# Field interactions of a recommendation tower: shared last tiles, moved transposes, a last layer on four column groups

**Profile.** The page is one execution under the profiler, slowest core; times in us unless marked ns, Lnnn a source line. Parts: engine busy times, 40 slices in busy tenths (PEclk is TensorE's granted clock), DMA queues, the critical chain, the costliest instruction groups (busy, mean ns, idle before and its releaser), DMA issues.

```text
span 240.1 us, 2982 instructions
## 1 busy us (share of the span) xinstructions
PE 230.3 (96%) x1200; PEld 87.7 (37%) x1200; DVE 165.7 (69%) x185; ACT 36.1 (15%) x53; POOL 100.1 (42%) x108
## 2 busy tenths in 40 slices
PE   0799999999999999999999999999999999999996
PEld 0466643333333333433333333333332333333441
DVE  0799757776777878798788698788687777860000
ACT  2000451400400040001300003000000400000223
POOL 0777777777777777777777600000000000000000
PEclk9999999999999999999999999999999999999999
DMA  6999998111111111111111100000000000000000
GB/s 169 383 382 389 383 385 277 30 25 30 27 27 30 22 27 30 27 27 23 29 27 29 27 3 0 0 3 0 0 0 3 0 0 0 3 0 0 1 0 0
DMA packets 8928, 16.92 MB, mean 70 GB/s; under 512 B 2610, under 2 KB 3394, under 8 KB 8915
## 3 DMA queue, kind: packets, MB, share of 16 engines
q1 hardware_dynamic: 5298, 13.16, 15.3%
q0 software_dynamic: 3328, 3.41, 6.7%
q10 hardware_dynamic: 288, 0.17, 0.2%
HBM read 16.73 MB, written 0.00 MB: 70 GB/s over the span
## 4 chain that ended last, share of the span: by engine, by line
PE 96%; DMA 2%; ACT 0%; DVE 0%; ACTq 0%; issue 0%
PE u_ps L342 49%; PE z_ps L362 24%; PE u_ps L316 7%; PE u_ps L370 6%; PE t_ps L327 3%; PE u_ps L402 3%; PE t_ps L316 3%; DMA consts_sb<-in_consts 2%; PE t_ps L408 1%; PE z_ps L359 0%; ACT y L266 0%; DVE prod L282 0%; ACTq L221 0%
## 5 line engine op out<-in xcount | busy, mean ns | idle before, releaser
L304 DVE TENSOR_TENSOR prod<-u_ps,e_pair 128x1024 f32<-128x1024 f32 x112 | 130.3, 1218 | 32.4 <-PE u_ps L342 29.0
L342 PE MATMUL u_ps<-e_pair,w 64*128 64x512 f32 x496 | 121.0, 607 | 0.0
L214 POOL DMA_INDIRECT rows<-in_tbl,idx x104 | 99.9, 960 | 36.7 <-issue 31.4
L342 PEld LDWEIGHTS u_ps<-e_pair,w 64*128 64x128 f32 x496 | 46.3, 186 | 66.4 <-issue 40.5
L362 PE MATMUL z_ps<-prod,consts_sb 128*32 128x512 f32 x496 | 59.8, 598 | 0.0
L362 PEld LDWEIGHTS z_ps<-prod,consts_sb 128*32 128x32 f32 x496 | 12.8, 109 | 42.3 <-issue 26.4
L232 ACT COPY e_pair<-t_ps 128x512 f32<-128x512 f32 x14 | 8.2, 585 | 117.6 <-PE t_ps L327 113.6
L282 DVE TENSOR_SCALAR prod<-rows,consts_sb 128x512 f32<-128x512 int32 x48 | 20.7, 495 | 6.8 <-DMA consts_sb<-in_consts 6.2
L316 PE MATMUL u_ps<-prod,h 128*64 128x512 f32 x64 | 16.3, 660 | 7.6 <-DVE prod L282 7.6
L316 PEld LDWEIGHTS u_ps<-prod,h 128*64 128x64 f32 x64 | 9.5, 152 | 13.5 <-DMA h<-in_hot 7.6
L370 PE MATMUL u_ps<-z,w_sb 128*128 128x512 f32 x32 | 14.3, 599 | 0.0
(11 more groups left out here) (19 smaller groups left out, 25.8 us busy)
## 6 DMA issues: line engine op xcount, KB each, us to landing
w<-in_kp SPq DMA_DIRECT2D x15, 512.0 KB, 15.5
rows<-in_tbl,idx POOLq DMA_INDIRECT x104, 2.5
rows<-in_hot_ids SPq DMA_DIRECT2D x6, 256.0 KB, 6.1
h<-in_hot SPq DMA_DIRECT2D x3, 512.0 KB, 6.8
w_sb<-in_w SPq DMA_DIRECT2D x1, 1024.0 KB, 18.6
w<-in_kp SPq DMA_DIRECT2D x2, 256.0 KB, 9.1
w_sb<-in_w SPq DMA_DIRECT2D x1, 512.0 KB, 17.9
consts_sb<-in_consts ACTq DMA_DIRECT2D x1, 100.0 KB, 5.8
```

The costliest lines, as they stand in the source:

```text
L214: nc.gpsimd.indirect_dma_start(out=rows[:, k % ROW_SLOTS, t, c % 2, :], out_offset=None, in_=tables[order[c]], in_offset=bass.IndirectOffs ...
L304: nc.vector.tensor_tensor(made, have, e_pair[:, j:j + 1, :].broadcast_to([P, 2, B]), ALU.mult).then_inc(prod_done, 1)
L342: last = nc.tensor.matmul(u_ps[:, m % U_SLOTS, side, :], w[own, m, :], e_pair[own, c // 2, :], start=True, stop=True)
```

**Starting point.**

| what | value |
|---|---|
| median of 3 runs | 242.5 us (241.92 to 242.67) |
| the profiled execution | 242.0 us, its span 240.1 us |
| TensorE matmul busy | 230.3 us (96%) |
| VectorE busy | 165.7 us (69%) |
| ScalarE busy | 36.1 us (15%) |
| gathers on GpSimd | 104 of 960 ns mean |
| share of TensorE in the chain of waits | 96% |
| of it products, line 342 / sums, line 362 | 49% / 24% |
| of it transposes, line 327 / last layer, line 408 | 3% / 1% |

**Reference program.**

```python
e = jnp.stack([tbl_0[ids[:, 0]], ..., tbl_31[ids[:, 31]]], axis=1)     # 512 x 32 x 64
row, col = np.triu_indices(32, k=1)
z = jnp.einsum('bni,oni,bno->bn', e[:, row], kernel, e[:, col])         # 512 x 496
h = jnp.concatenate([z, dense_ctx], axis=1)                             # 512 x 512
h = jnp.maximum(h @ W_top1 + b_top1, 0.0)                               # 512 x 512
h = jnp.maximum(h @ W_top2 + b_top2, 0.0)                               # 512 x 256
y = h @ W_top3                                                          # 512 x 1
```

**Change tried.** A quad is two blocks, four fields, named by p = k // 2. The unit that was left alone in each quad now shares a tile ("last") with that of the next quad, one on each row group, so that there are 124 tiles and not 128. For this `mixed` holds other fields in quads with even p, and its buffers are held until the shared tile is done. The transposes move from before tile FIRST[k] - 2 to a place between a burst of products and its sums; those of block 3 stand ahead of tile 0, and those of blocks 7 and 8 after tile FIRST[k] - 2. The last layer multiplies each 128 samples on its own column group, with 31 columns of zeros beside the weights, and the output is copied as 128 columns of 128 partitions, of which four are stored.

```diff
+def mixed_fields(p):
+    a, b, c, d = range(4 * p, 4 * p + 4)
+    return ((a, c), (a, d)) if p % 2 else ((b, c), (b, d))
 def tile_units(k, j):
-    if j == "single":
-        return [(1, 2 * k - 1, (2 * k - 2, 2 * k + 1))]
+    p = k // 2
+    if j == "last":
+        return [(0, 4 * (p - 1), mixed_fields(p - 1)[1]), (1, 4 * p + 1, mixed_fields(p)[1])]
     if j == "cross":
-        return [(0, 2 * k, (2 * k - 2, 2 * k - 1)), (1, 2 * k + 1, (2 * k - 2, 2 * k))]
+        return [(0, 2 * k, (2 * k - 2, 2 * k - 1)), (1, 2 * k + 1, mixed_fields(p)[0])]
...
-TILES = [(k, j) for k in range(NK) for j in list(range(k // 2 * 2)) + ["cross", "single"] * (k % 2)]
+TILES = [(k, j) for k in range(NK)
+         for j in list(range(k // 2 * 2)) + ["cross"] * (k % 2) + ["last"] * (k % 4 == 3)]
...
 for _k in range(HOT_BLOCKS, NK):
-    PE_AHEAD[FIRST[_k] - LEAD].append(("transpose", _k))
-    ACT_AHEAD[FIRST[_k] - LEAD].append(("whole", _k))
+    _m = FIRST[_k] - 2 if _k in (7, 8) else FIRST[_k] // BURST * BURST - 1
+    if _m < 0:
+        PE_AHEAD[0].append(("transpose", _k))
+    else:
+        PE_BETWEEN[_m].append(("transpose", _k))
+    ACT_AHEAD[_m + 1].append(("whole", _k))
     if _k % 2 == 1:
-        ACT_AHEAD[FIRST[_k] - LEAD].append(("mixed", _k // 2))
+        ACT_AHEAD[_m + 1].append(("mixed", _k // 2))
...
-                    act.wait_ge(prod_done, FIRST[k - 3])
-                nc.scalar.copy(mixed[0:D, p % 2, :, :], e_pair[0:D, k - 1:k, :].broadcast_to([D, 2, B]))
+                    act.wait_ge(prod_done, FIRST[k - 3 if p % 2 else k - 1])
+                one = slice(0, D) if p % 2 else slice(D, P)
+                nc.scalar.copy(mixed[0:D, p % 2, :, :], e_pair[one, k - 1:k, :].broadcast_to([D, 2, B]))
...
-            nc.scalar.copy(y[:], t_ps[0:1, :]).then_inc(y_done, 1)
+            nc.scalar.copy(y[:], t_ps[:, 0:P]).then_inc(y_done, 1)
...
-                if j == "single":
-                    dve.wait_ge(mixed_done, k // 2 + 1)
-                    nc.vector.tensor_tensor(made[:, 1, :], have[:, 1, :], mixed[:, k // 2 % 2, 1, :],
-                                            ALU.mult).then_inc(prod_done, 1)
+                if j == "last":
+                    nc.vector.tensor_tensor(made, have, mixed[:, :, 1, :], ALU.mult).then_inc(prod_done, 1)
...
                 multiply(m)
+                for _, n in PE_BETWEEN[m]:
+                    transpose_fields(n)
                 sum_units(at, STOPS[m])
...
-                last = nc.tensor.matmul(t_ps[0:1, :], w3_sb[:, n:n + 1], h2[:, n, :],
-                                        start=n == 0, stop=n == H2 // P - 1)
+                for q in range(GROUPS):
+                    last = nc.tensor.matmul(t_ps[GROUP * q:GROUP * (q + 1), 0:P], w3_sb[:, n, :],
+                                            h2[:, n, q * P:(q + 1) * P],
+                                            start=n == 0, stop=n == H2 // P - 1)
...
+    w3 = np.zeros((P, H2 // P, GROUP), np.float32)
+    w3[:, :, 0] = given["W_top3"].reshape(H2 // P, P).T
```

More of the change, by code:

```diff
@@ L69 @@
 BANK_FULL = [next(m for m in range(NT) if STOPS[m] >= BANK_UNITS * (q + 1)) for q in range(BANKS - 1)]
-LEAD = 2
 PE_AHEAD = [[] for _ in range(NT + 1)]
+PE_BETWEEN = [[] for _ in range(NT + 1)]
 ACT_AHEAD = [[] for _ in range(NT + 1)]
@@ L115, in tower @@
         w2_sb = sb("w2_sb", [P, H1 // P, H2])
-        w3_sb = sb("w3_sb", [P, H2 // P])
+        w3_sb = sb("w3_sb", [P, H2 // P, GROUP])
         b1_sb = sb("b1_sb", [P, H1 // P])
@@ L120, in tower @@
         h2 = sb("h2", [P, H2 // P, B])
-        y = sb("y", [1, B])
+        y = sb("y", [P, P])
         ident_sb, ones_sb = consts_sb[:, 0:P], consts_sb[:, P:P + 2 * GROUP]
@@ L199, in _ @@
             sp.wait_ge(y_done, 1)
-            sp.dma_start(out, y[:]).then_inc(stored, 16)
+            sp.dma_start(out, y[0:P:GROUP, :]).then_inc(stored, 16)
             sp.wait_ge(stored, 16)
@@ L477 @@
         "b2": np.ascontiguousarray(given["b_top2"].reshape(H2 // P, P).T),
-        "w3": np.ascontiguousarray(given["W_top3"].reshape(H2 // P, P).T),
+        "w3": w3,
         "dense_t": np.ascontiguousarray(given["dense_ctx"].T),
@@ L486 @@
           for n, a in arrays.items()}
-    out = nc.dram_tensor("out_y", (1, B), mybir.dt.float32, kind="ExternalOutput").ap()
+    out = nc.dram_tensor("out_y", (GROUPS, P), mybir.dt.float32, kind="ExternalOutput").ap()
     tables = {c: ap.pop(f"tbl_{c}") for c in order[HOT:]}
```

**Outcome.** Faster: a run takes 1.5% less time than it did.

The change takes 238.23 us (238.0 to 239.07, 4 runs) against 242.21 us (241.78 to 242.67, 4 runs) for the kernel before: a ratio of 0.9845, 95% interval 0.9822 to 0.9867. That is 4.0 us less. The profiled execution has a span of 236.3 us, 3.8 us less than the 240.1 us of before.

A forecast was written before the change was run, and what follows sets the result against it. TensorE, 96% busy, was taken to bound the kernel from the first product tile to the end. Terms of -3.4, -1.6, +0.7 and -0.8 us summed to -5.1 us, giving 237.4 us, between 236.3 and 238.6 us.

The forecast's parts named there:

- the shared tile: Product bursts: a single costs a whole tile of 0.86 us; eight singles become four shared tiles, -3.4 us.
- The splits: Product bursts cut by transposes: ten of thirteen before, only blocks 7 and 8 after; eight fewer at 0.20 us, -1.6 us.
- The wait of block 3: Before tile 0: block 3's transpose needs the bank ScalarE is still copying, +0.7 us.
- The step that failed: Early blocks: each gather lands some 2 us before its earlier transpose; otherwise five or six waits would give 243.5 us.
- The forecast's rate of gathers: Gathers take some 10 us a block, eight of 0.96 us with 0.3 us between, from about 6 us on.
- The last layer: Kernel's end: second half shrinks from about 0.9 to perhaps 0.4 us, smaller copy saves about 0.3 us; -0.8 us.

**Why the prediction was right in direction and 1.1 us too hopeful.**

The forecast was 237.4 us, between 236.3 and 238.6 us, and 5.1 us less than before; measured was 238.23 us, 4.0 us less. The direction was right and the time lies in the range, but one step of the argument failed and one term was mis-sized.

**The main cause of the gain is the shared tile.** Where one field ran alone on half of TensorE's rows, it cost a whole tile; eight such tiles became four. The forecast was 4 x 0.86 = 3.4 us. With the shared tiles alone (transposes and last layer as before) the stretch from the end of the look-up, the first part of the kernel, which the change leaves alone, to the last layer fell from 205.34 to 201.85 us, 3.49 us, one split of a burst included, and the kernel took 238.67 us against 241.64 us, a ratio of 0.987 (0.9822 to 0.9918).

**The splits were sized right.** A split is a burst of products cut in two by transposes. The forecast was eight splits fewer at 0.20 us, 1.6 us, and with the tiles 5.0 us. That stretch took 202.79 us in the change; less its two new waits, 0.77 and 1.71 us, it would take 200.31 us, 5.03 us less than before: 3.49 us with the shared tiles alone and 1.54 us for the other seven splits, 0.22 us each. With block 5's wait gone (weights held back) it took 201.10 us, block 3's 0.77 us included, which agrees to 0.02 us. The Trainium skill, "TensorEngine Tiling (Array Packing)", Key Properties, says that changing the tiling mode drains the engine; the trace fits this, as a burst cut in two by transposes takes 3.83 us of products and a whole one 3.63 us, though no run here tells a drain from another fixed cost.

**The wait of block 3 was sized right**: 0.7 us forecast, 0.77 us in the profile.

**The step that failed is that the gathers would land some 2 us ahead of every earlier transpose.** For every other block the rows were there, block 4's 3.2 us and block 6's 5.3 us ahead, but not for block 5, whose transposes now stand three tiles ahead of its first tile instead of two, and ahead of a group of sums. TensorE was ready for them at 40.03 us and began at 41.74 us, 1.71 us later. The forecast's rate of gathers, 10 us a block from 6 us on, was right: it puts the last one of block 5 near 36 us, and it was issued at 35.64 us. But 2 us to spare at 40 us leave some 2 us for the landing, near the 2.5 us that is the median of all gathers, and this one took 6.05 us, because the weights for the later tiles were still arriving (366 GB/s of DMA between 34 and 36 us). When those weights were held back, gathers of that time landed in 2.4 us. The Trainium skill, "DMA: Bandwidth & Descriptors", Queues, rings and completion order, says that each DMA engine takes packets in turn from the queues that have work for it; that fits a gather that is slow only while the weights stream. In the kernel before, the gathers were as slow there (5.4 to 6.0 us, the last of block 5 landing at 41.6 us), but TensorE asked only at 43.14 us, so no wait showed the risk, and the median of 2.5 us hid it.

With the waits of block 3 and block 5, moving the transposes cost 0.77 + 1.71 us and saved 1.54 us in the profiled execution: with the transposes alone put back, the same stretch took 201.85 us against 202.79 us for the change, 0.94 us less.

**The last layer was also mis-sized, by its store.** The forecast was 0.8 us less. The matmuls and the copy did become 0.88 us shorter (2.51 to 1.63 us), but the output now leaves from four partitions instead of one, and the store took 0.53 us longer from its issue to the end (1.53 to 2.06 us). What remains is 0.35 us. In all three other profiles with the new store this stretch, from last layer to end, is 3.65 to 3.72 us (3.69 us in the change); with the old one it is 4.04 us (the kernel before) and 4.10 us (shared tiles alone).

So the spans add up: -5.03 us for tiles and splits, +0.77 and +1.71 us for the two waits, -0.35 us at the end and -0.90 us from a look-up that ended earlier in the profiled execution come to -3.80 us, as measured.

The last of these is luck of the one execution, and no effect of the change that could be found. The end of the look-up lay between 29.82 and 31.39 us in six profiles with the same look-up code. It also interacts with the wait of block 5: TensorE asks for its rows 10.2 us after the look-up, while with the weights arriving they landed at 41.6, 41.7 and 41.8 us in the three profiles that show it, with look-ups that ended at 30.72, 29.82 and 30.10 us. So an early look-up is given back there. The kernel whose look-up ended 1.57 us later, with the weights held back and no wait, began its last layer at 232.49 us, the change at 232.61 us. This allows an estimate from these figures: with the look-up of the kernel before, 30.72 us, TensorE would have asked at 40.9 us and waited 0.8 us. The forecast's 5.1 us, less 0.8 us for this wait and 0.45 us for the last layer, then come to some 3.9 us, near the 4.0 us measured, and moving the transposes would have cost 0.77 + 0.8 us, about as much as it saved. By how much the wait of block 5 really costs the median, rather than the one profiled execution, is left open: with block 5 alone turned later, four runs gave 238.14 us (237.84 to 238.58), not apart from the change.

**What to carry to other kernels.**

Where two halves of TensorE ran side by side, a half-filled tile cost as much as a full one (a burst of four tiles took 3.63 us with one and without); count the tiles, not the units in them. Before work is moved earlier, compare its new time with the landing of its own input at that time of the kernel, not with the median latency: beside a bulk load a gather took 6.05 us here, and without it 2.4 us. And where a kernel's start varies by more than the effect sought, count from a fixed event in each trace to another rather than compare total times.

**What the hardware showed that was not expected.**

The look-up's speed at the start varies from run to run. The weight loads of its matmuls (start us, length us, count) in the change and then in the kernel with the weights held back:

```profile
8.35 0.23 PEld L332 LDWEIGHTS u_ps<-prod,h 128*64 128x64 f32 x1 [0.20 <-DVE prod L299]
8.77 0.23 PEld L332 LDWEIGHTS u_ps<-prod,h 128*64 128x64 f32 x1 [0.20 <-DVE prod L299]
...
10.06 4.93 PEld L332 LDWEIGHTS u_ps<-prod,h 128*64 128x64 f32 x23 [0.20 <-DVE prod L299]
```

```profile
12.62 0.23 PEld L334 LDWEIGHTS u_ps<-prod,h 128*64 128x64 f32 x1 [0.23 <-issue]
13.01 0.23 PEld L334 LDWEIGHTS u_ps<-prod,h 128*64 128x64 f32 x1 [0.16 <-issue]
13.44 1.62 PEld L334 LDWEIGHTS u_ps<-prod,h 128*64 128x64 f32 x8 [0.20 <-issue]
```

Both began at 7.44 us. The loads stand 0.42 us apart at first and 0.21 us later (4.93 us for 23), and the step came at 10.06 us in one and at 13.44 us in the other: 3.4 us more at half the rate, which is worth 1.7 us and matches the 1.57 us by which the look-ups differ. The other profiles fit: over all six, this stretch at half the rate lasted 2.6 to 6.0 us and the look-up, from its first load, 22.4 to 24.0 us, longest where the stretch was longest. The granted clock shown is 1.00 in both stretches, the upper of its two levels (2.4 GHz), so no row tells the reason. The Trainium skill, "TensorE: Matmul & The Clock Gate", Part 1, says that TensorE starts at 1.2 GHz and goes to 2.4 GHz once it has been busy, at a moment that varies from run to run; the factor of two and the variation agree with it, the granted clock shown does not.

A store of 2 KB from four partitions took 0.53 us longer than the same 2 KB from one: its issue went from 0.31 to 0.64 us, its packets from 2 to 8.
